# Filling Strassen turns with one quarter of a plain pair: 146 of 240 pair-blocks by Strassen's way instead of 135

## The chip, the core and the metric

One core of one Trainium2 chip runs the kernel. The metric is the device time of one execution in microseconds (us). The kernel before was timed in three runs: median 1237.42 us (1237.30 to 1237.46).

## What is computed

For each of the 120 pairs (i, j) of 16 fields, a batch of 2048 vectors of 256 numbers is multiplied by the pair's own 256x256 matrix, then by the second field's vector element by element, and a bias is added:

```python
p = emb_inputs[:, row_idx]          # field i of each pair
q = emb_inputs[:, col_idx]          # field j
out = jnp.einsum('bpe,pef->bpf', p, weight) * q + bias      # 2048 x 120 x 256, fp32
```

## The kernel before

**Blocks, rows, pairs.** The batch is split into 2 blocks of 1024 samples. A *row* is one block and one first field i; its *pairs* are all j > i. There are 30 rows with 2, 1, 3, 4, ... 15 pairs each per block, so the long rows stand at the end of a block, and 240 pair-blocks in all. Each fp32 operand is rounded to fp32r (the high part, cast by ScalarE) and the rest is the low part (VectorE for samples, GpSimd, called POOL in the profile, for weights). A product of two operands takes three matmuls (high by high, high by low, low by high) of a 128x128 weight tile on 512 samples.

**Plain and Strassen.** A plain pair-block has 2 output *halves* (m = 0, 1), each of 2 *quarters* (t = 0, 1: 512 samples each). A quarter is 2 products, 6 matmuls, so a plain pair-block has 24. Both quarters of a half are collected in the two banks of `sums`, then VectorE multiplies the half by the second field (L911), ScalarE adds the bias (L713) and SyncE (SP in the profile) stores it. By Strassen's way a pair-block needs 7 products, 21 matmuls (`product_1` to `product_7`, here P1 to P7), at the price of more work on the other engines: sums of weight blocks on POOL, sums of sample blocks (T1 to T4, once per row) on VectorE, two copies out of PSUM on ScalarE (`copy_p1`, L701, and `copy_p5`, L707), two adds in PSUM on VectorE (C22, L930, and C12, L948) and four multiplies by the second field (L915: C11, C22, C12, C21).

**Turns.** The program is a list of turns that every engine walks in the same order (`TURNS`, made by `all_turns`). In a turn the pair `a` begins (P1, P5, P6, P2) and the pair `b`, the `a` of the turn before, ends (P7, P3, P4). Between the products stand plain quarters, so that TensorE has work while other engines carry one product to the next. `halves_by_turn` and the table `SHARE` (Strassen pairs of a row by its number of pairs) decide how many plain halves each turn gets: 1 or 2. A turn with one half has 33 matmuls in the order P7, P1, P3, P5, quarter, P6, P4, quarter, P2. Since its half has two quarters, it is called a *two-quarter turn* below. There are 158 turns, 106 of them such two-quarter turns with both a and b.

**Waits around the change.** P6 adds onto P1 in the same PSUM bank, so it waits until ScalarE has copied P1 (`copied`, L701). P1 of the next turn waits until all four multiplies of the pair that ended are done, C21 last (`s_multiplied`). P7 waits for the C12 add, P4 for the C22 add, P2 for the low part of three weight blocks at once (L822 on POOL), which follows their cast on ScalarE (L668), which waits for the P3 before. The next row's samples are rounded in the middle of a row: ScalarE casts two tiles (L686, `round_row`) in one turn, and VectorE takes the low parts (L864, `low_row`) in the next two turns or in one, then T1 and T3 (L877). Results wait for their store in a ring of 14 tiles of 512 samples (`staged`, `STAGES`); before VectorE writes a tile it waits until the store that used it last has landed (`free_stages`, `FREED_BY`). SP issues stores and loads in one order: a turn's loads of fields (L475) stand before the load of weights and the C2 store (L459) of that turn.

## Time and profile before

| | |
|---|---|
| median of three runs | 1237.42 us |
| profiled execution: its own time | 1236.77 us |
| profiled execution: its span, first to last instruction | 1235.0 us |
| TensorE (PE) busy | 1223.6 us, 99% of the span |
| ScalarE (ACT) busy | 1023.5 us, 83% |
| VectorE (DVE) busy | 974.5 us, 79% |
| POOL busy | 788.8 us, 64% |
| DMA | 355.81 MB, 288 GB/s on the mean |

The profile is of one execution. A busy time is the union of an engine's instructions; consecutive instructions overlap by some hundredths of a microsecond, so the distance between two starts is shorter than the duration shown. Times in the timeline are counted from the start of the span.

### The profile page before, as it was taken

Reading aid. Unit: us, or ns where it says so; the run is one execution under the profiler, and the core shown is the slowest. Engines: PE = TensorE matmul, PEld = TensorE weight load, DVE = VectorE, ACT = ScalarE, POOL = GpSimd, SP = SyncE. Lnnn points to the kernel's source line nnn. Section 1 sums busy time; section 2 is a strip of 40 time slices with the busy share of each in tenths; the row PEclk is TensorE's granted clock in tenths of the full one; section 3 lists DMA queues with packets and bytes.
Section 4 is the critical chain, followed back from the end, with each engine's and each line's share of the span. In section 5 each row is a group of like instructions: output and inputs, shape, how many; then the busy total and the mean of one; then the engine's idle time right before and its main releaser. Section 6 shows DMA issues by size and latency. Waiting matters only on the chain.

```text
span 1235.0 us, 18996 instructions
## 1 busy us (share of the span) xinstructions
PE 1223.6 (99%) x5375; PEld 1008.7 (82%) x5375; DVE 974.5 (79%) x1257; ACT 1023.5 (83%) x1784; POOL 788.8 (64%) x1294
## 2 busy tenths in 40 slices
PE   9999999999999999999999999999999999999998
PEld 7878888888888888888878788888888888888886
DVE  5688898887878787786767789888888787878765
ACT  5678898888888888887867788898888888888886
POOL 2266776767767676766623766766766676767662
PEclk9999999999999999999999999999999999999999
DMA  8968987787777888879988788886987778798885
GB/s 318 332 228 292 316 306 278 283 291 278 279 263 257 281 280 298 299 267 347 369 324 291 232 290 318 303 296 240 320 285 254 271 266 296 253 309 296 292 304 221
DMA packets 144311, 355.81 MB, mean 288 GB/s; under 512 B 15952, under 2 KB 16080, under 8 KB 144208
## 3 DMA queue, kind: packets, MB, share of 16 engines
q1 hardware_dynamic: 144208, 354.61, 81.8%
q8 instruction: 44, 0.72, 0.2%
q14 instruction: 59, 0.48, 0.1%
HBM read 102.88 MB, written 251.66 MB: 287 GB/s over the span
## 4 chain that ended last, share of the span: by engine, by line
PE 96%; DVE 1%; ACT 1%; DMA 0%; issue 0%; SPq 0%; ACTq 0%; DVEq 0%
PE parts L543 52%; PE sums L534 40%; PE parts L534 5%; DVE x_split L864 1%; DVE staged L911 1%; ACT x_split L686 1%; DMA fields<-xt 0%; ACT staged L713 0%; ACT w_plain L649 0%; SPq L480 0%; SPq L425 0%; DVEq L907 0%; ACTq L685 0%; ACTq L648 0%
## 5 line engine op out<-in xcount | busy, mean ns | idle before, releaser
L534 PE MATMUL sums<-x_split,w_plain 128*128 128x512 f32 x2244 | 556.9, 389 | 2.4 <-DVE staged L911 2.1
L534 PEld LDWEIGHTS sums<-x_split,w_plain 128*128 128x128 f32 x2244 | 420.6, 188 | 91.7 <-issue 4.5
L543 PE MATMUL parts<-t_split,w_strassen 128*128 128x512 f32 x1620 | 428.6, 389 | 0.0
L915 DVE TENSOR_TENSOR staged<-parts,fields 128x512 f32<-128x512 f32 x540 | 360.6, 684 | 8.6 <-DMA out<-staged 4.0
L543 PEld LDWEIGHTS parts<-t_split,w_strassen 128*128 128x128 f32 x1620 | 304.1, 188 | 63.1
L911 DVE TENSOR_TENSOR staged<-sums,fields 128x1024 f32<-128x1024 f32 x187 | 228.7, 1223 | 150.5 <-PE sums L534 148.9
L713 ACT ACTIVATE staged<-staged,biases 128x1024 f32<-128x1024 f32 x210 | 241.9, 1152 | 100.7 <-DVE staged L911 100.6
L543 PE MATMUL parts<-x_split,w_strassen 128*128 128x512 f32 x1215 | 319.6, 389 | 0.0
L543 PEld LDWEIGHTS parts<-x_split,w_strassen 128*128 128x128 f32 x1215 | 228.0, 188 | 47.4
L789 POOL TENSOR_TENSOR w_plain<-raw,w_plain 128x256 fp32r<-128x256 f32 x210 | 157.3, 749 | 151.1 <-ACT w_plain L649 150.9
L822 POOL TENSOR_TENSOR w_strassen<-raw,w_strassen 128x384 fp32r<-128x384 f32 x135 | 152.0, 1126 | 157.6 <-ACT w_strassen L668 157.2
L726 ACT ACTIVATE staged<-staged,biases 128x1024 f32<-128x1024 f32 x135 | 155.2, 1150 | 34.8 <-DVE staged L915 34.8
L948 DVE TENSOR_TENSOR parts<-parts,p 128x512 f32<-128x512 f32 x135 | 93.6, 693 | 58.3 <-PE parts L543 57.8
L811 POOL TENSOR_TENSOR w_strassen<-raw,w_strassen 128x128 fp32r<-128x128 f32 x135 | 66.7, 494 | 109.7 <-ACT w_strassen L655 109.5
L707 ACT COPY p<-parts 128x512 f32<-128x512 f32 x135 | 79.0, 585 | 39.4 <-PE parts L543 35.0
L816 POOL TENSOR_TENSOR w_strassen<-s_raw,w_strassen 128x256 fp32r<-128x256 f32 x135 | 102.0, 756 | 1.3
L722 ACT ACTIVATE staged<-staged,biases 128x512 f32<-128x512 f32 x135 | 96.3, 713 | 3.4 <-DVE staged L915 2.6
L718 ACT ACTIVATE staged<-staged,biases 128x512 f32<-128x512 f32 x135 | 97.7, 724 | 0.0
L649 ACT CAST w_plain<-raw 128x256 fp32r<-128x256 f32 x210 | 84.5, 402 | 13.5 <-PE parts L534 6.3
L930 DVE TENSOR_TENSOR parts<-parts,p 128x512 f32<-128x512 f32 x135 | 93.1, 689 | 0.0
L864 DVE TENSOR_TENSOR x_split<-fields,x_split 128x1024 fp32r<-128x1024 f32 x60 | 80.2, 1348 | 7.5 <-ACT x_split L686 7.1
L701 ACT COPY parts<-parts 128x512 f32<-128x512 f32 x135 | 78.0, 577 | 0.0
(25 smaller groups left out, 971.5 us busy)
## 6 DMA issues: line engine op xcount, KB each, us to landing
out<-staged SPq DMA_DIRECT2D x345, 512.0 KB, 4.5
out<-staged SPq DMA_DIRECT2D x270, 256.0 KB, 3.4
raw<-wt SPq DMA_DIRECT2D x240, 256.0 KB, 4.1
fields<-xt SPq DMA_DIRECT2D x136, 256.0 KB, 5.1
fields<-xt SPq DMA_DIRECT2D x3, 1024.0 KB, 9.9
fields<-xt SPq DMA_DIRECT2D x2, 512.0 KB, 5.3
biases<-bt SPq DMA_DIRECT2D x1, 120.0 KB, 8.1
```

The lines of the kernel that those rows point to most:

```text
L534: mm = pe.matmul(bank, w_plain[:, w, m, PLAIN_BLOCK[m][c]], x_split[:, turn.row % 2, x, c, tile(t)], start=(c == 0 and w == HI and x == HI ...
L543: mm = pe.matmul(parts[:, bank], w_strassen[:, w, weights], samples(x), start=(opens and w == HI and x == HI), stop=(closes and w == LO), ...
L713: nc.scalar.activation(two_stages(half.h), two_stages(half.h), ACTF.Identity, bias=bias(half.unit, half.m)).then_inc(biased, 1)
L718: nc.scalar.activation(one_stage(h), one_stage(h), ACTF.Identity, bias=bias(s, 0)).then_inc(s_biased, 1)
L722: nc.scalar.activation(one_stage(h), one_stage(h), ACTF.Identity, bias=bias(s, 0)).then_inc(s_biased, 1)
L726: nc.scalar.activation(two_stages(h), two_stages(h), ACTF.Identity, bias=bias(s, 1)).then_inc(s_biased, 1)
L789: nc.gpsimd.tensor_tensor(w_plain[:, LO, half.m], raw_of(half.unit)[:, half.m::2], w_plain[:, HI, half.m].bitcast(F32), ALU.subtract).then ...
L816: nc.gpsimd.tensor_tensor(w_strassen[:, LO, W_S1:W_S2 + 1], s_raw[:], w_strassen[:, HI, W_S1:W_S2 + 1].bitcast(F32), ALU.subtract).then_in ...
L822: nc.gpsimd.tensor_tensor(w_strassen[:, LO, W_A12:W_S4 + 1], raw_of(s)[:, A12:A11 + 1], w_strassen[:, HI, W_A12:W_S4 + 1].bitcast(F32), AL ...
L911: nc.vector.tensor_tensor(two_stages(half.h), done, fields[:, place(*second_key(u)), m], ALU.mult).then_inc(multiplied, 1)
L915: nc.vector.tensor_tensor(one_stage(h), parts[:, bank], fields[:, place(*second_key(s)), m, tile(t)], ALU.mult).then_inc(s_multiplied, 1)
L948: nc.vector.tensor_tensor(parts[:, C12_BANK[s.n % 2]], parts[:, CHAIN[s.n % 2]], p5[:], ALU.add).then_inc(c12_added, 1)
```

## The change

The unit of filling becomes the quarter. A turn can hold 4, 2 or 1 plain quarters; a half may begin in one turn and end in the next, and what belongs to its end (multiply, bias, store) is done in the turn of its second quarter (`turn.ended`), what belongs to its beginning (preparing the next half's weights) in the turn of its first (`turn.begun`). `SHARE` is raised for 6 row lengths, which makes 146 Strassen pair-blocks of 240 and 169 turns: 90 two-quarter turns and 40 *one-quarter turns* with a and b. These stand in the middle of the rows of 10 to 15 pairs, 2, 4, 0, 2, 4 and 6 of them in the first block, 2, 4, 0, 2, 4 and 10 in the second. A one-quarter turn has 27 matmuls in another order: P1, P7, P5, P3, P6, P4, quarter, P2. On ScalarE `copy_p5` goes ahead of the cast of the three weight blocks in such a turn.

```diff
-SHARE = {15: 10, 14: 9, 13: 8, 12: 8, 11: 7, 10: 6, 9: 6, 8: 5, 7: 4, 6: 3, 5: 2}
+SHARE = {15: 11, 14: 10, 13: 9, 12: 8, 11: 8, 10: 7, 9: 6, 8: 5, 7: 4, 6: 3, 5: 2}
...
+    @property
+    def early(self):
+        return 0 < len(self.quarters) <= 2
...
-    halves = CHUNKS * (pairs - share)
-    halves -= CHUNKS * len(trail)
+    quarters = 4 * (pairs - share - len(trail))
+    if quarters < 2 * share:
+
+        twos = quarters - share
+        counts = [2] * (twos // 2) + [1] * (share - twos) + [2] * (twos - twos // 2)
+        return [(True, c) for c in counts] + trail
...
+                turn.quarters.append((half, t))
+                if t == TILES - 1:
+                    half.h = staged
+                    staged += 2
+                    turn.ended.append(half)
+                    unit.turn = turn.n
+                quarter += 1
...
+                elif len(quarters) == 2:
+                    if b:
+                        product_7(b)
+                    product_1(turn, a)
                     if b:
                         product_3(b)
                     product_5(a)
-                    plain(turn, turn.halves[0], 0)
+                    plain(turn, *quarters[0])
                     product_6(a)
                     if b:
                         product_4(b)
-                    plain(turn, turn.halves[0], 1)
-                product_2(a)
+                    plain(turn, *quarters[1])
+                    product_2(a)
+                else:
+                    product_1(turn, a)
+                    if b:
+                        product_7(b)
+                    product_5(a)
+                    if b:
+                        product_3(b)
+                    product_6(a)
+                    if b:
+                        product_4(b)
+                    plain(turn, *quarters[0])
+                    product_2(a)
...
-                if turn.prior:
-                    add_plain_bias(turn.prior.halves[-1])
+                if turn.prior and turn.prior.ended:
+                    add_plain_bias(turn.prior.ended[-1])
                 if a:
                     copy_p1(a)
                 if turn.k == 0 and has_t(turn.row):
                     round_t(turn.row, T3)
-                early = len(turn.halves) == 1
-                if early:
-                    round_a12(a)
-                    copy_p5(a)
+                if turn.early:
+                    if len(turn.quarters) == 2:
+                        round_a12(a)
+                        copy_p5(a)
+                    else:
+                        copy_p5(a)
+                        round_a12(a)
...
-                if early:
+                if turn.early:
                     prepare_row(turn)
-                else:
-                    multiply(turn.halves[0])
+                elif len(turn.ended) == 2:
+                    multiply(turn.ended[0])
...
-                multiply(turn.halves[-1])
+                if turn.ended:
+                    multiply(turn.ended[-1])
```

How this moves instructions is shown at three places, all in the first block's row of 11 pairs. TensorE, before: the third turn of that row, a two-quarter turn. The rows are P7; P1 and P3; P5; the first quarter; P6 (waits `copied`). P4, the second quarter and P2 follow.

```order
L543 MATMUL parts<-t_split,w_strassen 128x512 [waits c12_added,a12_lo_ready]
L543 MATMUL parts<-t_split,w_strassen 128x512 x2
L543 MATMUL parts<-x_split,w_strassen 128x512 [waits multiplied,s_multiplied,a11_lo_ready]
L543 MATMUL parts<-x_split,w_strassen 128x512 x5
L543 MATMUL parts<-t_split,w_strassen 128x512 [waits s12_lo_ready]
L543 MATMUL parts<-t_split,w_strassen 128x512 x2
L534 MATMUL sums<-x_split,w_plain 128x512 [waits multiplied,w_lo_ready]
L534 MATMUL sums<-x_split,w_plain 128x512 x5
L543 MATMUL parts<-t_split,w_strassen 128x512 [waits copied]
L543 MATMUL parts<-t_split,w_strassen 128x512 x2
```

TensorE, now: a one-quarter turn of the same row, in which P1 opens the turn and P6 comes after 12 matmuls, before any quarter (the rows are P1; P7; P5; P3; P6; P4).

```order
L557 MATMUL parts<-x_split,w_strassen 128x512 [waits s_multiplied,a11_lo_ready]
L557 MATMUL parts<-x_split,w_strassen 128x512 x2
L557 MATMUL parts<-t_split,w_strassen 128x512 [waits c12_added,a12_lo_ready]
L557 MATMUL parts<-t_split,w_strassen 128x512 x2
L557 MATMUL parts<-t_split,w_strassen 128x512 [waits s12_lo_ready]
L557 MATMUL parts<-t_split,w_strassen 128x512 x2
L557 MATMUL parts<-x_split,w_strassen 128x512 x3
L557 MATMUL parts<-t_split,w_strassen 128x512 [waits copied]
L557 MATMUL parts<-t_split,w_strassen 128x512 x2
L557 MATMUL parts<-t_split,w_strassen 128x512 [waits c22_added,a22_lo_ready]
L557 MATMUL parts<-t_split,w_strassen 128x512 x2
```

Before, 18 matmuls stand between the start of the turn and P6; now 12, and P1, which waits for the multiplies, stands first instead of fourth.

ScalarE, now, where that row rounds the next row's samples (L720, L686 before): the first one-quarter turn casts the two tiles around the C2 bias (L760), and the copy of P1 of the next one-quarter turn (L735) stands right behind.

```order
L695 CAST w_strassen<-s_raw 128x256 [waits p6_done,s_summed]
L707 CAST w_strassen<-raw 128x128 [waits p4_done]
L720 CAST x_split<-fields 128x2x512 [waits landed_1,p3_done,plain_done]
L760 ACTIVATE staged<-staged,biases 128x1024 [waits s_multiplied]
L720 CAST x_split<-fields 128x2x512 [waits landed_1,p3_done,plain_done]
L735 COPY parts<-parts 128x512 [waits s_multiplied,p1_done]
L741 COPY p<-parts 128x512 [waits c22_added,p5_done]
L702 CAST w_strassen<-raw 128x384 [waits p3_done,s_summed]
```

Before, the row rounded in a two-quarter turn, a plain bias stood between the second cast and the copy, and the copy was due after 18 matmuls.

VectorE, now, in the third one-quarter turn of that row: the low part of the second tile (L900, L864 before) stands between the C12 multiply and the C12 add, which C21 (the L951 behind it) follows.

```order
L966 TENSOR_TENSOR parts<-parts,p 128x512 [waits p7_done,s_multiplied,stored_3,stored_2]
L951 TENSOR_TENSOR staged<-parts,fields 128x512 [waits c22_added]
L951 TENSOR_TENSOR staged<-parts,fields 128x512 [waits p3_done,stored_4]
L900 TENSOR_TENSOR x_split<-fields,x_split 128x2x512 [waits x_hi_ready]
L984 TENSOR_TENSOR parts<-parts,p 128x512 [waits p6_done,copied]
L951 TENSOR_TENSOR staged<-parts,fields 128x512 [waits p4_done]
L951 TENSOR_TENSOR staged<-parts,fields 128x512 [waits p2_done,stored_4,landed_7]
```

The order on VectorE is as before; what moved is the work of TensorE beside it, a quarter less between P3 and the next turn's P1.

## Rows read from the trace of the kernel before

**Rows 1.** The page: busy time of the engines; GB/s in 40 slices.

```profile
PE 1223.6 (99%) x5375; PEld 1008.7 (82%) x5375; DVE 974.5 (79%) x1257; ACT 1023.5 (83%) x1784; POOL 788.8 (64%) x1294
...
GB/s 318 332 228 292 316 306 278 283 291 278 279 263 257 281 280 298 299 267 347 369 324 291 232 290 318 303 296 240 320 285 254 271 266 296 253 309 296 292 304 221
```

**Rows 2.** Groups: xcount | busy us, mean ns | idle us before, releaser.

```profile
L534 PE MATMUL sums<-x_split,w_plain 128*128 128x512 f32 x2244 | 556.9, 389 | 2.4 <-DVE staged L911 2.1
L543 PE MATMUL parts<-t_split,w_strassen 128*128 128x512 f32 x1620 | 428.6, 389 | 0.0
```

**Rows 3.** Waits of TensorE: us in total, times, longest us.

```profile
PE sums L534 <- DVE staged L911: 2.1, 2, 1.3
```

**Rows 4.** Chain that ended last, in order of time: start, us, what.

```profile
155.91 3.40 PE parts L543 x15
```

**Rows 5.** Timeline, a two-quarter turn from 314.19: start, us, engine, line, operation, idle.

```profile
313.81 1.23 DVE L911 TENSOR_TENSOR staged<-sums,fields 128x1024 f32<-128x1024 f32 x1 [0.77 <-PE sums L534]
...
314.19 0.84 PE L543 MATMUL parts<-t_split,w_strassen 128*128 128x512 f32 x3
...
315.07 1.16 ACT L713 ACTIVATE staged<-staged,biases 128x1024 f32<-128x1024 f32 x1 [0.84 <-DVE staged L911]
...
316.13 0.58 ACT L701 COPY parts<-parts 128x512 f32<-128x512 f32 x1
...
316.64 0.51 ACT L668 CAST w_strassen<-raw 128x384 fp32r<-128x384 f32 x1
...
317.23 1.02 POOL L822 TENSOR_TENSOR w_strassen<-raw,w_strassen 128x384 fp32r<-128x384 f32 x1 [1.06 <-ACT w_strassen L668]
317.48 1.85 DVE L864 TENSOR_TENSOR x_split<-fields,x_split 128x1024 fp32r<-128x1024 f32 x1
...
319.25 0.69 DVE L948 TENSOR_TENSOR parts<-parts,p 128x512 f32<-128x512 f32 x1
...
319.63 1.52 PE L534 MATMUL sums<-x_split,w_plain 128*128 128x512 f32 x6
319.83 0.30 ACT L673 CAST w_strassen<-raw 128x128 fp32r<-128x128 f32 x1
319.85 0.67 DVE L915 TENSOR_TENSOR staged<-parts,fields 128x512 f32<-128x512 f32 x1
...
321.67 0.62 PE L543 MATMUL parts<-t_split,w_strassen 128*128 128x512 f32 x2
```

**Rows 6.** Timeline, the turn before that (306.71), which follows a rounding turn (299.23).

```profile
307.08 1.04 ACT L686 CAST x_split<-fields 128x1024 fp32r<-128x1024 f32 x1
...
308.02 1.14 ACT L713 ACTIVATE staged<-staged,biases 128x1024 f32<-128x1024 f32 x1
...
309.07 0.57 ACT L701 COPY parts<-parts 128x512 f32<-128x512 f32 x1
...
310.00 1.22 DVE L864 TENSOR_TENSOR x_split<-fields,x_split 128x1024 fp32r<-128x1024 f32 x1
310.17 1.93 POOL L822 TENSOR_TENSOR w_strassen<-raw,w_strassen 128x384 fp32r<-128x384 f32 x1 [1.70 <-ACT w_strassen L668]
```

**Rows 7.** Timeline around TensorE's longest wait; PEld is the weight load.

```profile
70.80 1.22 DVE L911 TENSOR_TENSOR staged<-sums,fields 128x1024 f32<-128x1024 f32 x1 [1.08 <-PE sums L534]
...
72.14 0.53 PEld L534 LDWEIGHTS sums<-x_split,w_plain 128*128 128x128 f32 x3 [1.65 <-issue]
...
72.17 0.70 PE L534 MATMUL sums<-x_split,w_plain 128*128 128x512 f32 x2 [1.26 <-DVE staged L911]
```

**Rows 8.** Timelines of SP (its DMA queue) and of VectorE in the row of 15 pairs.

```profile
569.86 4.90 SPq L475 DMA_DIRECT2D fields<-xt  x8
...
575.28 0.43 SPq L459 DMA_DIRECT2D out<-staged  x1
...
579.01 1.23 DVE L911 TENSOR_TENSOR staged<-sums,fields 128x1024 f32<-128x1024 f32 x1 [0.77 <-PE sums L534]
...
584.84 0.69 DVE L915 TENSOR_TENSOR staged<-parts,fields 128x512 f32<-128x512 f32 x1 [2.68 <-DMA out<-staged]
```

More of the change, by code:

```diff
@@ L86, in __init__ @@
         self.a = self.b = None
-        self.halves = []
+        self.quarters = []
+        self.begun, self.ended = [], []
         self.h = None
@@ L137, in all_turns @@
         seconds = second_factors(row)
-        plan = halves_by_turn(row)
-        first = True
+        plan = quarters_by_turn(row)
+        first, quarter = True, 0
         for k, (with_a, count) in enumerate(plan):
@@ L297, in prepares @@
 def prepares(turn):
-    return [half.next for half in turn.halves if half.next and half.next.count >= 2]
+    return [half.next for half in turn.begun if half.next and half.next.count >= 2]
 def has_t(row):
@@ L323, in all_stores @@
         tiles += [(t.h_c11, 1)] if t.a else []
-        for h, length in tiles + [(half.h, 2) for half in t.halves]:
+        for h, length in tiles + [(half.h, 2) for half in t.ended]:
             freed_by[h] = sorted({holder[(h + k) % STAGES] for k in range(length)} - {None})
@@ L493, in _ @@
                 a, b = turn.a, turn.b
-                if turn.prior:
-                    store_plain(turn.prior.halves[-1])
+                if turn.prior and turn.prior.ended:
+                    store_plain(turn.prior.ended[-1])
                 if b:
                     store_c11(b, turn.prior.h_c11)
-                early = len(turn.halves) == 1
-                if early and b:
+                if turn.early and b:
                     store_c12(b, turn.h + 2)
@@ L503, in _ @@
                         load_behind_plain(half.unit)
-                if not early:
-                    store_plain(turn.halves[0])
-                    if b:
-                        store_c12(b, turn.h + 2)
+                if len(turn.ended) == 2:
+                    store_plain(turn.ended[0])
+                if not turn.early and b:
+                    store_c12(b, turn.h + 2)
                 for key, behind, c in loads_in(turn):
@@ L513, in _ @@
                     store_c2(b, turn.h)
-            store_plain(TURNS[-1].halves[-1])
+            store_plain(TURNS[-1].ended[-1])
             for h in range(STAGES):
@@ L528, in plain @@
                         pe.wait_ge(s_multiplied, 4 * (half.strassens - 1))
-                if turn.k == 0 and half is turn.halves[0]:
+                if half.opens:
                     pe.wait_ge(x_lo_ready, TILES * turn.row + t + 1)
@@ L591, in product_3 @@
             def product_3(b):
+                turn = TURNS[b.turn - 1]
+                if turn.opens:
+                    pe.wait_ge(x_lo_ready, TILES * (turn.row + 1))
                 product(C12_BANK[b.n % 2], W_S4, x_part(b, 1, 1), False, True, p3_done)
@@ L626, in _ @@
                         product_4(b)
-                    plain(turn, turn.halves[1], 0)
-                    plain(turn, turn.halves[1], 1)
-                else:
+                    plain(turn, *quarters[2])
+                    plain(turn, *quarters[3])
+                    product_2(a)
+                elif len(quarters) == 2:
+                    if b:
+                        product_7(b)
+                    product_1(turn, a)
                     if b:
@@ L632, in _ @@
                     product_5(a)
-                    plain(turn, turn.halves[0], 0)
+                    plain(turn, *quarters[0])
                     product_6(a)
@@ L676, in round_row @@
                 if row >= 2:
-                    act.wait_ge(plain_done, LAST_TURN[row - 2].halves[-1].count + 1)
+                    act.wait_ge(plain_done, LAST_TURN[row - 2].ended[-1].count + 1)
                     if row - 2 in LAST_STRASSEN:
@@ L737, in _ @@
                     round_weights(ready[0])
-                if turn.prior:
-                    add_plain_bias(turn.prior.halves[-1])
+                if turn.prior and turn.prior.ended:
+                    add_plain_bias(turn.prior.ended[-1])
                 if a:
@@ L774, in _ @@
                         round_row(turn.row + 1, 1)
-                if not early:
-                    add_plain_bias(turn.halves[0])
-                    if b:
-                        add_c12_bias(b, turn.h + 2)
+                if len(turn.ended) == 2:
+                    add_plain_bias(turn.ended[0])
+                if not turn.early and b:
+                    add_c12_bias(b, turn.h + 2)
                 if b:
@@ L782, in _ @@
                     round_row(turn.row + 1, 1)
-            add_plain_bias(TURNS[-1].halves[-1])
+            add_plain_bias(TURNS[-1].ended[-1])
         @block.gpsimd
@@ L988, in _ @@
                     multiply_c21(b, turn.h)
-                if not early:
+                if not turn.early:
                     prepare_row(turn)
```

120 lines of the change are left out of this document (58 added, 62 removed).

## The prediction

> **What bounds the kernel now.** The page's busy times come first: TensorE 99% of the span, no other engine above 83% [rows 1]. A share alone doesn't prove a bound, so the groups come next: 1,620 Strassen matmuls had 0.0 us of idle time before them, the 2,244 of plain halves 2.4 us [rows 2], of which one wait group is 2.1 [rows 3]. The chain of waits has 15 matmuls in 3.40 us [rows 4]: 0.2267 us each, one behind the other. So TensorE's own matmuls are the bound, all other work has cover, and the question is what the change does to that cover.
>
> The cover is read in a two-quarter turn of the timeline; I count from its start at 314.19 [rows 5]. TensorE needs 33 x 0.2267 = 7.48 us for it. VectorE multiplies the plain half of the turn before from -0.38, ScalarE adds its bias from 0.88 and copies P1 from 1.94 to 2.52. P6, which needs the copy, is due after 18 matmuls, at 4.08: 1.56 us to spare. C21 is multiplied until 6.33 (319.85 + 0.67), and the P1 that needs it is due at 8.16: 1.8 us to spare.
>
> What a late release costs shows at TensorE's longest wait: the multiply ended at 72.02, the weight load began at 72.14, the matmul at 72.17, 0.15 later; and two matmuls took 0.70 there instead of 0.62 [rows 7, 5]. So TensorE loses (end of the awaited operation + 0.23) - (due time), where that is positive. In the other direction, matmuls release ScalarE and VectorE 0.20 after their last slot: P4 ended at 319.63, ScalarE started at 319.83 [rows 5].
>
> **The change part by part, against the profiled execution (1236.77 us, 0.65 under the median of 1237.42).**
>
> *Removed.* 11 pair-blocks go from 24 to 21 matmuls: 33 x 0.2267 = **-7.48 us**, all of it on the path [rows 1, 4]: 5,342 matmuls instead of 5,375. ScalarE, VectorE and POOL get more work per matmul, but they have room on the mean; what counts is when they finish.
>
> *A one-quarter turn by itself.* P1, P7, P5, P3, P6, P4, quarter, P2: due times 0, 0.68, 1.36, 2.04, 2.72, 3.40, 4.08, 5.44, and 6.12 for the next P1. The first of each two such turns follows the end of a half; the multiply, bias and copy run as above, so P1's copy ends at 2.52 and P6 starts at 2.72: 2.52 + 0.23 - 2.72 = 0.03 in each of 20 turns, of which two go under the next heading. 18 x 0.03 = **+0.5**. If ScalarE's release is 0.1 slower than VectorE's in rows 7 it is 2.3; if it is faster, 0. C22's add, the second copy and the weights have 0.3 us and more to spare by the same count, so they cost nothing.
>
> *ScalarE's rounding of the next row.* Now two L686 casts go into one turn, and the second still runs 1.41 into the next, pushing bias and copy: the copy ends 309.64 - 306.71 = 2.93 into it [rows 6]. Before, that was covered up to 4.08. In the rows of 10 pairs the turn after is now a one-quarter turn: 2.93 + 0.23 - 2.72 = 0.44. In the rows of 11 and 14 pairs the rounding turn is itself short: its list runs 7.65 + 1.04 = 8.69 us against 6.12, so the cast ends 2.57 into the next, the copy (0.94 after the cast's start, no bias between) at 3.05: 3.05 + 0.23 - 2.72 = 0.56 each. In the rows of 13 pairs the turn after has two quarters: nothing. Two blocks x (0.44 + 0.56 + 0.56) = **+3.1**. Lower bound: half of it, if the casts overlap their neighbours more.
>
> *VectorE's low parts of the next row.* The pass L864 takes 1.22 alone [rows 6]. In the two-quarter turn POOL's L822 started 0.25 before it, and the pass took 1.85, ending 1.08 after POOL's end; where the pass was first, POOL's 1.02 became 1.93, ending 0.88 after the pass [rows 5, 6]. One of the two always loses. Before, that was hidden, since the C12 add behind it was due at 5.03 anyway. In a one-quarter turn P3 ends at 2.72, VectorE's C12 multiply starts at 2.99, the pass at about 3.57, and POOL's L822 (cast from 2.95, 0.59 from cast to POOL as in rows 5) at about 3.54. If POOL is first, the pass ends at 5.65, the add at 6.26, C21 at 6.86: P1 of the next turn loses 0.97, or, where the next turn has two quarters, P7 0.37. If VectorE is first, L822 ends at 5.67 and P2 loses 0.46. It is too close to call; I take the middle: 0.4 in the row of 10 pairs (second one-quarter turn), 0.7 in the row of 11 (third), 0.3 for T1 and T3 in that row's fourth. Where the rounding already delayed TensorE by 0.56, nothing is added. Two blocks x 1.4 = **+2.8**; ends 1.8 and 3.7.
>
> Here the Trainium skill speaks against the change: "SBUF — State Buffer", section "Who interferes with whom", has a VectorE instruction with two SBUF inputs contend with GpSimd reads, the loser blocked for the winner's whole instruction. The pass would then end at 318.25 + 1.22 = 319.47; the row ends at 319.33, so the lock is there and 0.14 milder; by the page's reading the sum would be up to 0.8 more, by no lock at all some 2.5 less. The rows decide.
>
> *The last row now begins with a one-quarter turn*, with T3's low part in the same place: **+0.2** (0 to 1).
>
> *The store ring in the row of 15 pairs, first block.* Eight loads of fields held SP from 569.86 to 574.76, the C2 store went out at 575.28, and VectorE waited 2.68 us for its tile until 584.84 [rows 8]. That turn began at 564.43 (579.01 + 0.38 - 2 x 7.48), so the tile came free 20.4 after the start of the turn that loads. The wait cost TensorE nothing: C12 there had 2 us and more of cover. After the change the same loads fall into a one-quarter turn (the second of six) with the same bytes before and behind them, and the tile of that C2 store (0 of 14) is next written by the plain half that ends two turns later, at 12.24 + 5.74 = 17.98: 2.4 late. Multiply until 21.6, bias, copy until 23.3; P6 of the next turn is due at 18.36 + 2.72 = 21.08: 23.3 + 0.23 - 21.1 = **+2.4**. That delay lets the following stores land in time. Bounds: 0 if the backlog is a little shorter, 4 if a second wait follows. Outside this row I charge nothing for the ring.
>
> Sum: -7.48 + 0.5 + 3.1 + 2.8 + 0.2 + 2.4 = +1.5 us. On the profiled execution 1238.3; on the median 1237.42 + 1.5 = **1238.9 us**. About 0.2% (2.5 us) is what a measurement of this kernel can tell from no change, so this is "no change": the gain is spent on waits that had cover before.
>
> **Rivals.**
> - *The store ring does not stall and the low parts cost half* (faster). The ring's margins in the one-quarter turns are mostly longer, and DMA ran at up to 369 GB/s in only two slices [rows 1]. Then -7.48 + 0.5 + 3.1 + 0.3 + 0.2 = -3.4: 1234.0. Against it: the loads and their queue are untouched, and the lock shows in both orders. Chance 0.17.
> - *P6 pays a toll in each turn that follows the end of a half* (slower). No row shows ScalarE releasing TensorE; if that takes 0.15 more than VectorE's release, 18 x 0.15 = 2.7 comes on top: 1241.6. It decides from 0.06 per turn on (1.0 us, across 0.2%). For it: only 0.2 us lie between copy and P6 in 18 turns, and matmuls need 0.20 to release others. Against: VectorE's release needs 0.12 to the weight load. Chance 0.33, with small overruns elsewhere counted here.
> - *The change does not do what it says*: excluded by the instruction order, 33 matmuls fewer and 40 turns in the new order.
>
> **How the numbers follow.** Forecast (within 0.2%): 0.50. Faster 0.17, slower 0.33. Low end: ring 0, rounding 2/3, low parts 1.8: -3.0 gives 1234.4, taken as 1234.2; high end: toll at 2.3, low parts 3.7, one late wait more: about +5, 1242.3. Some 0.1 lies beyond each end.
>
> **What would show it.** Right: 0.03 or less idle before P6 in steady one-quarter turns; 0.4 to 0.6 before P6 behind the rounding in the rows of 10, 11 and 14 pairs, waiting for the copy L735; 0.4 to 1.0 before P1, P7 or P2 in the turns with low parts, with VectorE's L900 or POOL's L859 near 2 us; one wait over 2 us in the row of 15 pairs behind a store. Wrong: TensorE without idle there (then the time falls below 1235), or 0.1 and more before P6 in each second one-quarter turn of the last row, which has ten of them and no rounding.

## The result and the profile after

| | before | the change |
|---|---|---|
| median of 13 runs each, same chip | 1237.46 us (1236.52 to 1238.13) | 1240.66 us (1238.59 to 1242.73) |
| ratio | | 1.0027, 95% interval 1.0019 to 1.0035 |
| profiled execution / its span | 1236.77 / 1235.0 us | 1242.73 / 1240.9 us |
| TensorE's matmuls | 5,375 | 5,342 |

The change is slower by 3.2 us, 0.27%, just above the 0.2% that counts as a difference. The time is inside the range; "no change" was forecast. The change's profiled run is its slowest; a second profile of the same kernel (the run e9_change_again below) took 1240.43 us.

The page of the change, busy times, as in [rows 1]; then the groups of [rows 2], with idle time before them and its releaser at the end of the line:

```profile
PE 1222.7 (99%) x5342; PEld 1002.1 (81%) x5342; DVE 998.2 (80%) x1301; ACT 1038.9 (84%) x1839; POOL 827.1 (67%) x1360
...
L548 PE MATMUL sums<-x_split,w_plain 128*128 128x512 f32 x1980 | 494.8, 390 | 2.5 <-DVE staged L947 2.1
L557 PE MATMUL parts<-t_split,w_strassen 128*128 128x512 f32 x1752 | 462.2, 391 | 4.7 <-ACT parts L735 3.1
...
L557 PE MATMUL parts<-x_split,w_strassen 128*128 128x512 f32 x1314 | 346.4, 389 | 1.4 <-issue 1.4
```

TensorE still shows 99%: as before, the share says nothing. The groups do. The Strassen matmuls on T tiles, which had 0.0 us of idle time before them [rows 2], now have 4.7; the plain halves have 2.5 as they had 2.4. TensorE's waits name the sources (us in total, times, longest us):

```profile
PE parts L557 <- ACT parts L735: 3.1, 5, 2.4
PE sums L548 <- DVE staged L947: 2.1, 2, 1.2
...
PE parts L557 <- issue: 1.4, 2, 0.7
PE parts L557 <- DVE parts L984: 1.3, 4, 0.5
```

The second row is the old wait of [rows 3]. The others are new: five waits for P1's copy (L735), one of them 2.4 us long, two waits that the view puts down to no releaser (`issue`; they are P1's waits for C21, as shown below), and four for the C12 add (L984).

These rows count idle time only, and leave out what a late start takes from the overlap of matmuls. So a second count was made of every trace: the distance from one matmul's start to the next beyond 0.2267 us, added up by product and turn (below: *lost*). Before, 6.89 us are lost, 6.73 of them in the rows of 1 to 6 pairs and the rest in losses of up to 0.03 each. After, 19.78:

| lost, us | before | after | second profile | predicted |
|---|---|---|---|---|
| P6 behind the rounding (6 turns) | 0 | 2.65 | rounding and low parts together: | 3.1 |
| low parts, T1 and T3 (6 turns) | 0 | 4.13 | 6.69 | 2.8 |
| row of 15 pairs, first block (the ring) | 0 | 4.23 | 2.47 | 2.4 |
| opening of the last row | 0 | 0.41 | 0.39 | 0.2 |
| losses up to 0.03 each | 0.16 | 0.91 | about 0.9 | 0.5 (P6's toll) |
| rows of 1 to 6 pairs | 6.73 | 7.45 | 7.04 | 0 more |
| first plain matmul starts at | 8.27 | 8.84 | 8.84 | 0 later |

For the first profile the sum is 12.89 more lost, 0.57 later, less 7.48 for the matmuls: +5.98, against 1242.73 - 1236.77 = 5.96 measured. The matmuls were saved, and the losses outgrew them.

### The profile page after: what moved, and what is told of

The parts are those of the page before. It is cut to its first block, busy times and chain, and to the rows that moved or that the text cites. A ratio compares the mean times of both kernels' runs of the same rounds, so it can differ in the third digit from the quotient of the medians.

```text
span 1240.9 us, 19222 instructions
## 1 busy us (share of the span) xinstructions
PE 1222.7 (99%) x5342; PEld 1002.1 (81%) x5342; DVE 998.2 (80%) x1301; ACT 1038.9 (84%) x1839; POOL 827.1 (67%) x1360
## 4 chain that ended last, share of the span: by engine, by line
PE 88%; ACT 4%; DVE 3%; DMA 2%; issue 2%; SPq 0%; DVEq 0%; ACTq 0%
PE parts L557 51%; PE sums L548 33%; PE parts L548 4%; DMA out<-staged 1%; DVE staged L947 1%; ACT x_split L720 1%; DVE x_split L900 1%; ACT staged L747 1%; DMA fields<-xt 1%; ACT parts L735 1%; DVE parts L966 0%; DVE staged L951 0%; ACT staged L760 0%; ACT p L741 0%; DVE parts L984 0%
## 5 line engine op out<-in xcount | busy, mean ns | idle before, releaser
L548 PE MATMUL sums<-x_split,w_plain 128*128 128x512 f32 x1980 | 494.8, 390 | 2.5 <-DVE staged L947 2.1
L557 PE MATMUL parts<-t_split,w_strassen 128*128 128x512 f32 x1752 | 462.2, 391 | 4.7 <-ACT parts L735 3.1
L548 PEld LDWEIGHTS sums<-x_split,w_plain 128*128 128x128 f32 x1980 | 371.5, 188 | 82.3 <-issue 4.3
L951 DVE TENSOR_TENSOR staged<-parts,fields 128x512 f32<-128x512 f32 x584 | 389.4, 685 | 30.2 <-PE parts L557 25.2
L557 PEld LDWEIGHTS parts<-t_split,w_strassen 128*128 128x128 f32 x1752 | 328.2, 188 | 78.0 <-ACT parts L735 6.3
L557 PE MATMUL parts<-x_split,w_strassen 128*128 128x512 f32 x1314 | 346.4, 389 | 1.4 <-issue 1.4
L557 PEld LDWEIGHTS parts<-x_split,w_strassen 128*128 128x128 f32 x1314 | 246.1, 188 | 53.9 <-POOL w_strassen L848 2.2
L947 DVE TENSOR_TENSOR staged<-sums,fields 128x1024 f32<-128x1024 f32 x165 | 201.6, 1222 | 99.1 <-PE sums L548 95.1
L859 POOL TENSOR_TENSOR w_strassen<-raw,w_strassen 128x384 fp32r<-128x384 f32 x146 | 161.1, 1103 | 156.8 <-ACT w_strassen L702 156.8
L826 POOL TENSOR_TENSOR w_plain<-raw,w_plain 128x256 fp32r<-128x256 f32 x188 | 140.7, 748 | 130.8 <-ACT w_plain L683 130.8
L760 ACT ACTIVATE staged<-staged,biases 128x1024 f32<-128x1024 f32 x146 | 168.1, 1151 | 37.7 <-DVE staged L951 37.5
L984 DVE TENSOR_TENSOR parts<-parts,p 128x512 f32<-128x512 f32 x146 | 101.3, 694 | 49.3 <-PE parts L557 49.0
L848 POOL TENSOR_TENSOR w_strassen<-raw,w_strassen 128x128 fp32r<-128x128 f32 x146 | 74.1, 508 | 98.1 <-ACT w_strassen L689 97.9
L752 ACT ACTIVATE staged<-staged,biases 128x512 f32<-128x512 f32 x146 | 105.7, 724 | 0.0
L756 ACT ACTIVATE staged<-staged,biases 128x512 f32<-128x512 f32 x146 | 104.1, 713 | 0.5
L735 ACT COPY parts<-parts 128x512 f32<-128x512 f32 x146 | 84.3, 577 | 6.4 <-DVE staged L951 6.4
L900 DVE TENSOR_TENSOR x_split<-fields,x_split 128x1024 fp32r<-128x1024 f32 x60 | 80.6, 1355 | 8.8 <-ACT x_split L720 8.6
```

The source lines that it names most:

```text
L548: mm = pe.matmul(bank, w_plain[:, w, m, PLAIN_BLOCK[m][c]], x_split[:, turn.row % 2, x, c, tile(t)], start=(c == 0 and w == HI and x == HI ...
L557: mm = pe.matmul(parts[:, bank], w_strassen[:, w, weights], samples(x), start=(opens and w == HI and x == HI), stop=(closes and w == LO), ...
L752: nc.scalar.activation(one_stage(h), one_stage(h), ACTF.Identity, bias=bias(s, 0)).then_inc(s_biased, 1)
L756: nc.scalar.activation(one_stage(h), one_stage(h), ACTF.Identity, bias=bias(s, 0)).then_inc(s_biased, 1)
L760: nc.scalar.activation(two_stages(h), two_stages(h), ACTF.Identity, bias=bias(s, 1)).then_inc(s_biased, 1)
L826: nc.gpsimd.tensor_tensor(w_plain[:, LO, half.m], raw_of(half.unit)[:, half.m::2], w_plain[:, HI, half.m].bitcast(F32), ALU.subtract).then ...
```

## The experiments

All are variants of the change. Where an edit adds to another, the text says so. Ratios are to the kernel before, run beside them on the same chip; *lost* is from each run's trace.

**e1_rows_reordered.** The one-quarter turns leave the places where the next row is prepared: up to four two-quarter turns stand at the end of a row, where rounding, low parts and T1, T3 fall, and the one-quarter turns go ahead of them. In the rows of 10 and 11 pairs the preparation also begins later and takes both low parts in one turn, so that it fits into these four. The rows of 15 pairs are left as in the change.

```diff
-        counts = [2] * (twos // 2) + [1] * (share - twos) + [2] * (twos - twos // 2)
+        tail = twos - twos // 2 if i_row(row) else min(twos, 4)
+        counts = [2] * (twos - tail) + [1] * (share - twos) + [2] * tail
...
+    if turn.row % ROWS in (9, 10):
+        late = 4
...
-    return turn.row not in LAST_STRASSEN or turn.length <= 5 or row_field(turn.row + 1) in (0, 1, START)
+    return (turn.row not in LAST_STRASSEN or turn.length <= 5 or turn.row % ROWS in (9, 10)
+            or row_field(turn.row + 1) in (0, 1, START))
```

> Edit: the one-quarter turns of the rows of 10, 11 and 14 pairs are moved toward the start of their rows, and the rows of 10 and 11 pairs round the next row one turn later with both low parts in one turn, so that the second sample cast and all low passes and T sums fall into two-quarter turns; the number of matmuls is unchanged. Theory (the waits come from the rounding work meeting one-quarter turns): the waits before P6, P1 and P7 in these rows, 6.8 us in the profile of the change, go, and about 0.4 per block comes for T3 in a row that now opens with a one-quarter turn: 6.0 us less than the change, near 1234.7 us. Rival (a one-quarter turn is short of cover by itself, wherever it stands): the waits move along with the turns, and the time stays within 1.5 us of the change.

Measured: 1234.42 us, ratio 0.9979 (0.9970 to 0.9988). The rows of 10, 11, 13 and 14 pairs lose 0.82 instead of 6.78, all of it in the two rows of 11 pairs, which now open with a one-quarter turn; the row of 15 pairs still loses 4.13. So 6 us of the loss hang on which turn the preparation falls into, not on one-quarter turns as such: there are as many of them (40) as in the change. The edit moves the turns and, in two rows, the preparation; how much each did was not tried alone.

**e2_row15_as_before.** The first block's row of 15 pairs keeps 10 Strassen pairs, which costs 3 matmuls.

```diff
-    share = SHARE.get(pairs, 0)
+    share = 10 if row == ROWS - 1 else SHARE.get(pairs, 0)
```

> Edit: only the first block's row of 15 pairs gets back its 10 Strassen pairs and its two-quarter turns, which adds 3 matmuls (0.7 us). Theory (the store ring meets the burst of eight field loads, and only the shorter turn lacks the cover): the wait of 4.2 us in that row goes, VectorE still waits about 2.7 us for a store there: 3.5 us less than the change, near 1237.2. Rival (the burst and the queue are now later or longer, whatever the turns hold): TensorE still waits 2 to 4 us there, and the time is 0.7 us more than the change.

Measured: 1239.87 us, ratio 1.0018 (1.0009 to 1.0027). That row loses nothing, although VectorE still waits there for stores, the longest time 2.26 us:

```profile
586.45 0.69 DVE L951 TENSOR_TENSOR staged<-parts,fields 128x512 f32<-128x512 f32 x1 [2.26 <-DMA out<-staged]
...
589.71 1.22 DVE L947 TENSOR_TENSOR staged<-sums,fields 128x1024 f32<-128x1024 f32 x1 [1.36 <-DMA out<-staged]
```

So the wait is old and only its cover was lost, as predicted. The median fell by only 0.8 us where 3.5 were expected. That expectation took the 4.2 us lost in the change's slowest run as the usual loss (the second profile below lost 2.47), and two things were given back: 3 matmuls (0.68) and 0.83 more in the last row's opening, which nobody expected. There the two engines swapped places. In the change, VectorE's pass L906 came 0.14 before POOL's L859, and POOL was the loser:

```profile
1162.49 0.68 DVE L906 TENSOR_TENSOR t_split<-t_raw,t_split 128x512 fp32r<-128x512 f32 x1
1162.63 1.41 POOL L859 TENSOR_TENSOR w_strassen<-raw,w_strassen 128x384 fp32r<-128x384 f32 x1 [1.67 <-ACT w_strassen L702]
```

In e2 POOL came 0.07 before, the pass took 1.49 instead of 0.68, and the next turn's P1 lost 0.87 instead of P2 0.155 (e12, which shares this edit, shows the same swap; what shifted the two against each other by 0.21 us was not followed up):

```profile
1158.94 1.01 POOL L859 TENSOR_TENSOR w_strassen<-raw,w_strassen 128x384 fp32r<-128x384 f32 x1 [2.32 <-ACT w_strassen L702]
1159.01 1.49 DVE L906 TENSOR_TENSOR t_split<-t_raw,t_split 128x512 fp32r<-128x512 f32 x1
```

**e3_low_after_c21.** In one-quarter turns VectorE takes the low part behind C21 instead of ahead of the C12 add.

```diff
-                    prepare_row(turn)
+                    if len(turn.quarters) == 2:
+                        prepare_row(turn)
...
-                if not turn.early:
+                if not turn.early or len(turn.quarters) == 1:
```

> Edit: in one-quarter turns VectorE does the low pass (and the T sums) after the C21 multiply instead of before the C12 add; nothing else moves. Theory (C21 and the C12 add are late because the pass stands ahead of them and is held up by POOL): the 4.1 us of waits before P1 and P7 in the rows of 10 and 11 pairs go, 3 to 4 us less than the change, near 1237. Rival (the lock decides, not the place: the pass now meets POOL's low part of A11, which P1 needs): P1 waits 0.5 to 1 us in the same turns for L848, and the time falls by less than 1.5 us.

Measured: 1238.29 us, ratio 1.0008 (0.9999 to 1.0017). The six losses of the low parts (P7 0.41, P1 0.94, P7 0.72 in each block) became six of P1, 0.45 to 0.49 each: 2.78 instead of 4.13. (The row of 15 pairs lost 1.44 in this profile, less than in either of the change's; this adds to the gain of 2.4 us in the median.) The rival's mechanism came true: the pass is no longer slowed, but POOL is, one instruction later:

```profile
325.47 1.21 DVE L900 TENSOR_TENSOR x_split<-fields,x_split 128x1024 fp32r<-128x1024 f32 x1
325.60 1.41 POOL L848 TENSOR_TENSOR w_strassen<-raw,w_strassen 128x128 fp32r<-128x128 f32 x1 [0.40 <-ACT w_strassen L689]
...
327.06 0.53 PEld L557 LDWEIGHTS parts<-x_split,w_strassen 128*128 128x128 f32 x3 [0.62 <-POOL w_strassen L848]
327.06 0.97 PE L557 MATMUL parts<-x_split,w_strassen 128*128 128x512 f32 x3 [0.20 <-POOL w_strassen L848]
```

L848 takes 0.46 when undisturbed and 1.41 here; P1 needs its weights and starts 0.05 after its end. Neither of the two places tried in a one-quarter turn is free for a low-part pass; this one costs two thirds of the other.

**e4_second_cast_later.** If a one-quarter turn follows, the row's second rounding cast waits until that turn's P1 copy is done.

```diff
+                if postponed:
+                    round_row(turn.row + 1, 1)
+                    postponed = False
...
-                    round_row(turn.row + 1, 1)
+                    postponed = turn.next.row == turn.row and len(turn.next.quarters) == 1
+                    if not postponed:
+                        round_row(turn.row + 1, 1)
```

> Edit: where a one-quarter turn follows the rounding turn, ScalarE's second sample cast goes behind the copy of P1 of that turn instead of ahead of it; nothing else moves. Theory (the second cast makes the copy late): the waits before P6 behind the rounding, 2.65 us in the profile of the change, go; in the rows of 10 pairs P2 may lose 0.25 each: 2.2 us less than the change, near 1238.5. Rival (P6 is late for the bias or for the whole list of ScalarE, not for this cast): P6 waits as before, and the time stays within 0.7 us of the change.

Measured: 1241.09 us, ratio 1.0027 (1.0016 to 1.0038). The expected gain of 2.2 us did not come. All six losses of P6 are gone, and in the same six turns P2 loses 0.39 to 0.50: 2.66 us in place of 2.65. The row of 11 pairs:

```profile
317.09 1.22 DVE L906 TENSOR_TENSOR x_split<-fields,x_split 128x1024 fp32r<-128x1024 f32 x1
...
317.45 1.74 POOL L865 TENSOR_TENSOR w_strassen<-raw,w_strassen 128x384 fp32r<-128x384 f32 x1 [1.10 <-ACT w_strassen L702]
...
319.24 1.23 PEld L557 LDWEIGHTS parts<-x_split,w_strassen 128*128 128x128 f32 x6 [0.64 <-POOL w_strassen L865]
319.24 1.42 PE L557 MATMUL parts<-x_split,w_strassen 128*128 128x512 f32 x5 [0.21 <-POOL w_strassen L865]
```

With VectorE's pass first, POOL's three weight blocks (1.02 alone) take 1.74, and P2 waits for them. (In the rows of 10 pairs they take 1.23 but start 0.5 later in the turn.) In the change the same delay was there, hidden behind the 0.48 that P6 had already lost:

```profile
318.18 1.73 POOL L859 TENSOR_TENSOR w_strassen<-raw,w_strassen 128x384 fp32r<-128x384 f32 x1 [1.08 <-ACT w_strassen L702]
```

So the two losses of such a turn lie one over the other, and taking away one alone gives nothing.

**e12_reordered_row15_before.** e1 and e2 together.

> Edit: the reordered rows of e1 and, as in e2, the first block's row of 15 pairs with its 10 Strassen pairs and two-quarter turns (3 matmuls more, 0.7 us). Theory (ring wait and rounding waits are separate costs that add): e1's remaining wait in that row, 4.1 us in its profile and about 3 in its median, goes and its spread of 3.3 us narrows to 1.5: near 1232.1 us. Rival (with the rounding waits gone TensorE runs ahead and meets the ring or another wait elsewhere): over 1234.

Measured: 1233.84 us, ratio 0.9967 (0.9955 to 0.9980). The row of 15 pairs loses 0, the last row 1.24 (the swap of e2 again, P1 0.86), the rows of 10 to 14 pairs 0.85. The runs lie within 0.9 us of one another, as expected, but the time is 1.7 above the 1232.1 named; 0.83 of that is the swap.

**e5_loads_spread.** e1, and in the row of 15 pairs SP issues its field loads (256 KB each) as 4, 4, 2, 2, 2, 2, ... from the third turn on, instead of 4, 8, 2, 2, 0, 0, 2, 4, 2; the last two go out in the first turn of the next row, and the bytes are the same in all.

```diff
+        if t.row == ROWS - 1 and t.k >= 3:
+            most = 2 if t.k == 3 else 1
+        issued[t.n], waiting = waiting[:most], waiting[most:]
...
-                for key, behind, c in loads_in(turn):
+                for key, behind, c in SPREAD[turn.n]:
```

> Edit: e1 with 11 Strassen pairs and one-quarter turns in the first block's row of 15 pairs, but SP issues its field loads there at most two and then one at a time per turn (two DMAs of 256 KB each) instead of eight DMAs in one turn; bytes and matmuls are as in e1. Theory (the burst of loads, not the number of bytes of the row, makes the C2 store late): no wait of TensorE in that row, 3 us less than e1 in the median: near 1231.4. Rival (the row as a whole asks for more than the DMA engines move): the wait moves to a later turn of the row, within 1 us of e1.

Measured: 1232.01 us, ratio 0.9955 (0.9943 to 0.9968). The row loses 0.33 instead of 4.13.

**e6_store_before_loads.** e1, and in that row SP issues the weights' load and the C2 store ahead of the fields' loads.

```diff
-                for key, behind, c in loads_in(turn):
-                    load_field(key, behind, c)
+                first = turn.row != ROWS - 1
+                if first:
+                    for key, behind, c in loads_in(turn):
+                        load_field(key, behind, c)
...
+                if not first:
+                    for key, behind, c in loads_in(turn):
+                        load_field(key, behind, c)
```

> Edit: e1, with SP issuing the field loads of the first block's row of 15 pairs behind the C2 store of the same turn instead of ahead of it. Theory (one line of DMAs in which bytes wait behind bytes): the C2 tile comes free in time, but the stores of the next turn stand behind the eight loads; VectorE then waits for the C11 tile ahead of the C22 add, and TensorE loses about 1.7 us there: 1 us less than e1, near 1233.2. Rival (only SP's issue of that one store counts): no wait in the row, near 1231.4.

Measured: 1234.18 us, ratio 0.9970 (0.9959 to 0.9982). The store that went ahead is in time, but a later one is not:

```profile
583.90 0.70 DVE L979 TENSOR_TENSOR parts<-parts,p 128x512 f32<-128x512 f32 x1 [2.27 <-DMA out<-staged]
```

VectorE waits 2.27 for it ahead of the C22 add, and P4 loses 1.23. In this one profile the row loses 1.47 instead of 4.13; the interval of the median overlaps that of e1. Whoever stands behind the eight loads is late: what must go is the burst, as e5 shows, not its place in the queue.

**e8_spread_and_openings.** e5, and the rows of 11 pairs and the last row open with two-quarter turns.

```diff
+        if row % ROWS == 10:
+            tail = 3
+        if row == BLOCKS * ROWS - 1:
+            tail = 0
...
-        late = 4
+        late = 4 if turn.row % ROWS == 9 else 3
...
-    return has_t(turn.row + 1) and turn.left == {3: 1, 4: 1}.get(turn.length, 2)
+    last = 1 if turn.row % ROWS == 10 else 2
+    return has_t(turn.row + 1) and turn.left == {3: 1, 4: 1}.get(turn.length, last)
```

> Edit: e5, and no row opens with a one-quarter turn: the row of 11 pairs and the last row of 15 begin with a two-quarter turn, the row of 11 rounds one turn later still and sums T1 to T4 in one turn. Theory (T3's low part in an opening one-quarter turn costs 0.3 to 0.45 each, three times): 1.2 us less than e5, near 1230.2, TensorE without a wait over 0.1 us in any row of 5 pairs and more. Rival (squeezing the T work of the row of 11 pairs into its last two turns makes a wait there): as e5 or 1 us more.

Measured: **1231.15 us, ratio 0.9949 (0.9935 to 0.9962)**, the best here. Nothing over 0.03 is lost in the rows of 10 to 14 pairs or in the last, 0.20 in the row of 15 pairs. All of TensorE's waits that the view names stand in the rows of 1 to 6 pairs, as before the change:

```profile
PE sums L576 <- DVE staged L975: 2.1, 2, 1.2
PE parts L648 <- DVE t_split L1031: 1.4, 1, 1.4
PE parts L576 <- DVE x_split L928: 1.1, 3, 0.6
```

The gain is 6.7 us by the medians (1237.86 beside it) of the 7.48 that 33 matmuls are worth.

**e9_change_again.** The change itself, for a second profile and a second set of runs.

> No edit: the change itself once more, for a second profile and as the partner of e10 on the same chip. Theory (what differs between its runs, 1238.6 to 1242.7, is the wait at the store ring and the first loads; all other waits are fixed by the order): the waits behind the rounding and the low parts, 6.8 us in the first profile, are the same within 0.3 us; the wait in the first block's row of 15 pairs differs, between 0.5 and 4.5 us. Rival (all waits vary a little): the sums of both kinds differ by more than 0.5 us.

Measured: 1241.43 us, ratio 1.0031 (1.0019 to 1.0042); profiled 1240.43. The rows of 10 to 14 pairs lose 6.69 (6.78 in the first profile), the last row 0.39 (0.41), the row of 15 pairs 2.47 (4.23). What the order of instructions sets repeats within 0.1 us; what the stores and the clock set does not.

**e10_spread_alone.** The change with the spread loads of e5, nothing else.

> Edit: the change with nothing but its field loads of the first block's row of 15 pairs spread over the turns, as in e5. Theory: the ring wait goes and the waits behind rounding and low parts stay: 2 to 3.5 us less than the change run beside it, near 1238, and runs within 2 us of one another. Rival (the ring wait of the profile was an exception of one run): within 1 us of the change.

Measured: 1238.69 us, ratio 1.0008 (0.9999 to 1.0017). The row of 15 pairs loses 0.37, the others 6.78 as in the change. VectorE's wait for the store is 1.17 where it was 3.45, and most of that has cover:

```profile
569.85 2.65 SPq L505 DMA_DIRECT2D fields<-xt  x4
...
582.94 1.23 DVE L962 TENSOR_TENSOR staged<-sums,fields 128x1024 f32<-128x1024 f32 x1 [1.17 <-DMA out<-staged]
```

So the burst costs 2.0 to 2.7 us in the medians (1240.66 and 1241.43 less 1238.69), and the preparation of rows about 6 (e1): both causes stand, each on its own.

## Why the prediction came out where it did, step by step

**The bound and the matmuls: right.** 5,342 matmuls at 0.2267 us. In the last row the chain of the change reads (start, us, what)

```profile
1170.52 4.76 PE parts L557 x21
1175.28 1.36 PE sums L548 x6
1176.64 4.76 PE parts L557 x21
```

that is 6.12 us for a one-quarter turn, as worked out, and -7.48 in all. e8 shows that most of it can be had. (The code raises `SHARE` for five row lengths, 10, 11, 13, 14 and 15, not six; the 11 pair-blocks are two for each length and one more in the last row, which goes from 9 to 11.)

**P6's toll of 0.03 in 18 turns, +0.5: too high, and its rival fell.** The rows above have no gap, turn after turn. Where P6 loses no more than 0.03 (32 one-quarter turns), it loses 0.12 us in all. ScalarE's copy releases TensorE about as fast as VectorE's multiply does: in the timeline of the row of 11 pairs the copy ends at 317.17 and the weight load starts 0.05 later:

```profile
315.66 1.03 ACT L720 CAST x_split<-fields 128x1024 fp32r<-128x1024 f32 x1
...
316.60 0.57 ACT L735 COPY parts<-parts 128x512 f32<-128x512 f32 x1
...
317.22 1.23 PEld L557 LDWEIGHTS parts<-t_split,w_strassen 128*128 128x128 f32 x6 [0.62 <-ACT parts L735]
317.22 1.65 PE L557 MATMUL parts<-t_split,w_strassen 128*128 128x512 f32 x6 [0.20 <-ACT parts L735]
```

The forecast's slower rival needed that release to be slower, and named 1241.6 us; the time came nearer to it than to the forecast, but by the "small overruns elsewhere" that were counted with it, not by its toll.

**Rounding, +3.1: right, 2.65.** The rows just shown are this term: the turn began at 314.14, the copy ended 3.03 into it (3.05 predicted), and P6 lost 0.48 (0.56 predicted). 0.375 in the row of 10 pairs (0.44), 0.46 to 0.50 in the others; nothing in the row of 13 pairs. Each is 0.06 to 0.10 below, since the release took 0.05 and not 0.12. No row of the prediction shows the 7.65 us of ScalarE's list ([rows 6] with the turn's start give 307.08 - 299.23 = 7.85); the rounding turn of the change began at 308.01 and its second cast at 315.66, which is 7.65. e4 adds what the prediction didn't see: P2 had the same delay ready underneath.

**Low parts, +2.8: right in its mechanism, too small; 4.13.** This is the term that failed, and at two steps. The larger one is the 0.3 us for T1 and T3, put down without a working: 0.72 in each block, 0.84 too little in all. The smaller one is "It is too close to call; I take the middle": POOL was first in all six of these turns, by 0.02 to 0.08 us. For the row of 11 pairs this is the costly order, and its low part cost 0.94 on the mean where 0.7 was taken, 0.47 too little in all. In the row of 10 pairs the two orders were worked out at nearly the same price, and 0.4 was right. The first fence is the third one-quarter turn of the row of 11 pairs and the start of the turn after:

```profile
324.37 1.02 POOL L859 TENSOR_TENSOR w_strassen<-raw,w_strassen 128x384 fp32r<-128x384 f32 x1 [1.12 <-ACT w_strassen L702]
324.44 2.03 DVE L900 TENSOR_TENSOR x_split<-fields,x_split 128x1024 fp32r<-128x1024 f32 x1
...
326.39 0.69 DVE L984 TENSOR_TENSOR parts<-parts,p 128x512 f32<-128x512 f32 x1
...
327.74 0.53 PEld L557 LDWEIGHTS parts<-x_split,w_strassen 128*128 128x128 f32 x3 [1.10 <-POOL w_strassen L848]
327.77 0.93 PE L557 MATMUL parts<-x_split,w_strassen 128*128 128x512 f32 x3 [0.71 <-issue]
```

The pass ends at 326.47 and the add at 327.08. C21 follows, from 326.99 to 327.66, and the weight load starts 0.08 after that. P1 lost 0.955, and 0.915 in the other block, against 0.97 for "POOL first" and 0.7 taken. Note the releaser: the view names POOL's L848, but that had ended at 326.79, 0.95 earlier; a wait for several semaphores is put down to one of them, and the neighbouring rows show which it was. The pass ended 1.08 after POOL's end, as in [rows 5]. The Trainium skill, "SBUF — State Buffer", section "Who interferes with whom", calls the shared ports of the two engines an exclusive lock, with the loser blocked for the whole instruction of the winner. This would be 325.39 + 1.22 = 326.61, and the row has 326.47: the trace again agrees but for 0.14.

In the row of 10 pairs P7 lost 0.41, where 0.37 was worked out for that order. T1 and T3 in the row of 11 pairs, the largest miss:

```profile
331.46 1.02 POOL L859 TENSOR_TENSOR w_strassen<-raw,w_strassen 128x384 fp32r<-128x384 f32 x1 [1.07 <-ACT w_strassen L702]
331.48 2.41 DVE L913 TENSOR_TENSOR t_raw<-fields 128x512 f32<-128x512 f32 x2
...
333.81 0.69 DVE L984 TENSOR_TENSOR parts<-parts,p 128x512 f32<-128x512 f32 x1
...
334.64 0.93 PE L557 MATMUL parts<-t_split,w_strassen 128*128 128x512 f32 x3 [0.47 <-DVE parts L984]
```

They are two passes, 2.41 us together behind POOL, against 2.03 for the low part alone. Per block: 0.41 + 0.94 + 0.72 = 2.07, not 1.4.

**The store ring, +2.4: right in place; 2.47 in one profile, 4.23 in the other.** The loads, the store and the wait stand where they were put, as in [rows 8]:

```profile
570.69 4.61 SPq L490 DMA_DIRECT2D fields<-xt  x8
...
575.81 0.43 SPq L474 DMA_DIRECT2D out<-staged  x1
...
585.82 1.23 DVE L947 TENSOR_TENSOR staged<-sums,fields 128x1024 f32<-128x1024 f32 x1 [3.45 <-DMA out<-staged]
...
588.14 0.58 ACT L735 COPY parts<-parts 128x512 f32<-128x512 f32 x1
...
588.77 2.81 PE L557 MATMUL parts<-t_split,w_strassen 128*128 128x512 f32 x6 [2.37 <-ACT parts L735]
```

The multiply of the plain half two turns later waits 3.45 for its tile, and bias, copy and P6 follow: 2.37 us of idle TensorE. The tile came free 20.66 us after the start of the turn that loads (565.16), where 20.4 was carried over from before. Of the remaining 1.86 of the 4.23, 1.76 are the clock's (below): these six matmuls take 2.81 us instead of 1.52 and the next six 1.99. Five profiles with this row as in the change lost 1.44 (e3), 2.47, 3.91 (e4), 4.13 (e1) and 4.23, so that hitting 2.4 within 0.1 in one of them is partly luck. e10 and e5 show that the burst of loads is the cause; e2 shows that the wait for stores was there with cover.

**The last row's opening, +0.2: 0.4.** P6 0.26 and P2 0.155, within its 0 to 1. Which of the two engines is late there hangs on 0.14 us: a shift of 0.21 turned the order round in e2.

**Not in the sum.** 0.57 at the first plain matmul and 0.3 to 0.7 in the rows of 1 to 6 pairs, which both kernels have in the same order. Over the runs here the first plain matmul starts between 8.49 and 8.84 us. Most of the rest stands in the first turn of all, whose second quarter lost 0.49 us before, 1.01 and 0.80 in the two profiles of the change, and 0.02 (e8) to 1.20 (e2) in the others, which all begin alike. So this moves from run to run. Before has one profile (8.27), and whether part of the difference in the start belongs to the change stays open.

**The sum.** Taken over the second profile, whose ring behaved as forecast, the change is 3.66 us above the profiled run of before, against +1.5: low parts +1.3, first loads and early rows +0.9, toll and small losses +0.2, last row +0.2, rounding -0.45. The low parts are the largest of these. With them alone put right the forecast would have been 2.8 and "slower"; with the rounding put right too it would be 2.35, still just under the 2.5 us. So the side of that line was decided by small terms, and part of the 3.66 by first loads that vary with the run. That the time lies inside the range while the named outcome, "no change", was just missed says more for the mechanisms, four of which were found where they were put, than for their sizes.

## What to carry to other kernels

When a change shortens a turn, list every job that the turn carried only because it was long (here a rounding, a low part, a burst of loads), and move these jobs to turns that stay long before shortening the others: the same 33 matmuls were worth +3.2 us in one order and -6.7 in another. Give every term a working of its own: the one that had none here missed by most. Where two engines arrive within a tenth of a microsecond of each other and one must lose, charge the costlier order: the six turns here all met in the same order, so nothing averaged out, and e2 shows that a small shift can turn the order round. And take away one wait only after looking at what is late right behind it: in e4 an equal one came up.

## What the hardware showed that was not expected

**The clock after the ring's wait.** Mean granted clock in stretches (a row has the stretch, its length, the busy time of PE, PEld, DVE, ACT and POOL, and last granted clock, DMA share and GB/s) of the change's profile around the 2.37 us in which TensorE stood idle:

```profile
584.00:588.70 4.70, 2.40 (x11) 1.67 (x9) 2.83 (x4) 1.62 (x3) 1.69 (x4) 1.00 1.05 411
588.70:590.20 1.50, 1.43 (x4) 1.16 (x5) 0.98 (x2) 1.50 (x5) 0.48 (x1) 0.57 1.09 309
590.20:591.60 1.40, 1.40 (x5) 1.12 (x4) 0.70 (x1) 1.40 (x5) 0.99 (x3) 0.50 1.03 361
591.60:593.00 1.40, 1.40 (x6) 1.09 (x6) 0.69 (x1) 0.97 (x3) 1.40 (x3) 0.74 1.06 417
593.00:595.00 2.00, 2.00 (x10) 1.66 (x9) 0.69 (x1) 0.53 (x2) 1.92 (x5) 1.00 1.03 415
```

It fell to 0.50, the lower level of 1.2 GHz, when the matmuls began again, and was back at 2.4 GHz by 593: 1.76 us lost (12 matmuls in 2.81 + 1.99 - 2 x 1.52). In the second profile TensorE stood idle for 2.19 us at the same place and the clock stayed:

```profile
584.90:590.50 5.60, 3.41 (x15) 2.51 (x14) 4.91 (x7) 3.85 (x7) 1.63 (x3) 1.00 1.06 393
```

It also fell after 2.40 us of idle time in e1 (0.73 over 584.90 to 590.50) and after 2.0 in e4 (0.84 over the same stretch), so the length of this wait alone doesn't tell when. The 19 timed runs of the change split along it: 7 with a mean granted clock of 0.997 or 0.998 took 1242.09 to 1242.73 us, 12 with 0.999 or 1.000 took 1238.59 to 1241.07. So part of the spread of the change's runs goes with the clock; where it fell is known for the two profiled runs alone.

**Release times.** A copy of ScalarE and an instruction of POOL let the weight load start 0.05 us after their end (317.17 to 317.22, and 327.01 to 327.06 in e3); a multiply of VectorE 0.08 and, in [rows 7], 0.12.
